# Second layer of a graph network: the one-hot steps begin at each unit's lowest target

**Profiler page.** The page is one execution under the profiler, slowest core; times in us unless marked ns, Lnnn a source line. Parts: engine busy times, 40 slices in busy tenths (PEclk is TensorE's granted clock), DMA queues, the critical chain, the costliest instruction groups (busy, mean ns, idle before and its releaser), DMA issues.

```text
span 2755.7 us, 72892 instructions
## 1 busy us (share of the span) xinstructions
PE 1997.1 (72%) x22372; PEld 1592.0 (58%) x22373; DVE 1783.2 (65%) x4138; ACT 1012.2 (37%) x1975; POOL 1458.3 (53%) x1390
## 2 busy tenths in 40 slices
PE   4566665337777777777766789988898888888880
PEld 1334443225666666656644567777777777777770
DVE  6989877337677677777689945555555555555545
ACT  1227876225555555554434522222222212111110
POOL 5678878866666666676357644333333333332300
PEclk7777877569889899898967689999989989888975
DMA  5222222152011111111046521111111100000019
GB/s 223 34 33 36 37 37 36 25 156 79 23 24 24 23 23 24 23 24 23 13 156 203 189 54 36 35 35 30 33 29 29 29 29 27 28 26 27 25 35 341
DMA packets 150568, 159.58 MB, mean 58 GB/s; under 512 B 41466, under 2 KB 117386, under 8 KB 150506
## 3 DMA queue, kind: packets, MB, share of 16 engines
q1 hardware_dynamic: 82728, 90.94, 10.3%
q0 software_dynamic: 52608, 42.08, 8.5%
q10 hardware_dynamic: 15170, 25.85, 2.5%
HBM read 103.85 MB, written 54.91 MB: 58 GB/s over the span
## 4 chain that ended last, share of the span: by engine, by line
PE 39%; DVE 19%; issue 17%; POOL 10%; DVEq 8%; DMA 5%; ACT 1%; SPq 0%; ACTq 0%; POOLq 0%
PE p_out L911 13%; PE p_sum L934 12%; PE p_sum L845 8%; POOL rows L531 5%; POOL message_sums L542 4%; PE coefficients L902 4%; DVE edge_stats L1170 2%; DVEq L1326 2%; DMA message_sums<-tile_sums,sum_rows 2%; DVE weighted L1336 2%; DVEq L1404 2%; DVE edge_stats L1155 1%; DVE node_table L1326 1%; DVE cen L1089 1%; DVE node_table L1183 1%
## 5 line engine op out<-in xcount | busy, mean ns | idle before, releaser
L579 POOL DMA_INDIRECT rows<-h_rows,gather_rows x392 | 370.0, 944 | 676.3 <-PE p_tr L895 573.9
L531 POOL DMA_INDIRECT rows<-in_x,sorted_gather_rows x576 | 557.8, 968 | 246.9 <-issue 169.5
L845 PE MATMUL p_sum<-msg_hi,weighted 128*128 128x65 bf16 x2704 | 396.9, 214 | 178.4 <-DVE node_table L1326 115.1
L934 PE MATMUL p_sum<-msg_hi,same 128*128 128x64 bf16 x2344 | 362.0, 211 | 125.2 <-issue 86.3
L845 PEld LDWEIGHTS p_sum<-msg_hi,weighted 128*128 x2704 | 281.5, 104 | 214.8 <-issue 208.2
L845 PE MATMUL p_sum<-msg_mid,weighted 128*128 128x64 bf16 x2704 | 397.4, 211 | 0.0
L845 PE MATMUL p_sum<-msg_lo,weighted 128*128 128x64 bf16 x2704 | 396.5, 207 | 0.0
L911 PEld LDWEIGHTS p_out<-wpair,weighted 128*128 128x128 f32 x3136 | 378.3, 198 | 18.3 <-issue 5.7
L1398 DVE TENSOR_TENSOR weighted<-coefficients,hT 128x2048 f32<-128x2048 f32 x98 | 224.6, 2292 | 246.2 <-PE coefficients L902 242.4
L911 PE MATMUL p_out<-wpair,weighted 128*128 128x64 f32 x3136 | 372.3, 279 | 1.2 <-ACT msg_lo L718 1.2
L934 PE MATMUL p_sum<-msg_mid,same 128*128 128x64 bf16 x2344 | 360.4, 206 | 0.0
(11 more groups left out here) (211 smaller groups left out, 3800.4 us busy)
## 6 DMA issues: line engine op xcount, KB each, us to landing
segment_types<-in_edge_type SPq DMA_DIRECT2D x97, 192.0 KB, 2.7
message_sums<-weighted ACTq DMA_DIRECT2D x13, 980.0 KB, 15.4
node_table<-message_sums SPq DMA_DIRECT2D x6, 2080.0 KB
x_rows<-weighted SPq DMA_DIRECT2D x48, 256.0 KB
h_rows<-hb SPq DMA_DIRECT2D x48, 256.0 KB
weighted<-x_rows SPq DMA_DIRECT2D x48, 256.0 KB
out<-weighted ACTq DMA_DIRECT2D x48, 256.0 KB
rows<-in_x,sorted_gather_rows POOLq DMA_INDIRECT x576
```

Of the source, the lines that this page charges most:

```text
L531: pool.indirect_dma_start(out=rows[b][:, u, e, :], out_offset=None, in_=x[:, :], in_offset=bass.IndirectOffsetOnAxis(ap=place, axis=0)).th ...
L579: pool.indirect_dma_start(out=rows1[b][:, u, :], out_offset=None, in_=h1_dram[:, :], in_offset=bass.IndirectOffsetOnAxis(ap=gidx[:, 0, t:t ...
L845: m = mm(step_sum[:, ds(half, 1), r, 0:w].rearrange("p k w -> p (k w)"), hot[:, ds(half, 1), at:at + P].rearrange("p k n -> p (k n)"), par ...
L934: m = mm(step1[:, ds(half, 1), r, :].rearrange("p k w -> p (k w)"), hot1[:, ds(half, 1), at:at + P].rearrange("p k n -> p (k n)"), part[b] ...
```

**Timings so far.**

| | before |
|---|---|
| median of 3 runs | 2764.88 us (2758.11 to 2770.69) |
| profiled execution, its own time | 2757.49 us |
| span of its profile | 2755.7 us |
| PE busy | 1997.1 us (72%) |
| DVE busy | 1783.2 us (65%) |
| POOL busy | 1458.3 us (53%) |
| mean granted clock of PE, share of full | 0.841 |
| from 1600 to 2600 us: PE busy | 878.8 us of 1000 |
| from 1600 to 2600 us: DVE busy | 538.4 us of 1000 |

**Task.**

```python
dst = jnp.minimum((50000 * uniform(key, (50000,)) ** 2.0).astype(int32), 49999)
o = jnp.argsort(dst); src = src[o]; dst = dst[o]

h = relu(layernorm(x))
x = x + L0(h)                       # first layer: pair MLP with a gate, mean by src
h = relu(layernorm(x))
# second layer
seg = dst * 32 + etype
agg_rel = segment_sum(h[src], seg, 50000 * 32).reshape(50000, 32, 64)
agg = einsum('nrf,rb->nbf', agg_rel, coeff).reshape(50000, 8 * 64)
x = x + relu(agg @ W.reshape(8 * 64, 64) + h_bias + h @ loop_weight)
```

**Patch.** A step's window of 512 nodes no longer is a group of the table. It begins at the unit's lowest target, rounded down to a multiple of 4, so a unit whose targets span at most the window takes one step. The targets are made relative to that start once, early on. Row p of the sums still is row p of the table: the window begins at some row of one group and goes on from row 0 of the next, so the compared numbers are read from a doubled iota at an offset. The add to the table becomes two adds of all 128 rows, to the group and to the one behind it, each multiplied by a column of zeros and ones that says which rows belong there; the table gets a 99th group for it. The step table, the constants and two small tiles' places change with it.

```diff
@@ -76,8 +76,13 @@
         minus = sb("minus_ident", [P, P], BF16)
         iota512 = sb("iota512", [P, GN], F16)
         iota16 = sb("iota16", [P, RT], F16)
+        iota_round = sb("iota_round", [P, R, 2 * P], F16)
         group_base = sb("group_base", [P, NG])
+        rows_from = sb("rows_from", [P, P])
         diff = sb("column_less_row", [P, P])
+        rows_to = diff
         row_i = sb("row_i", [P, 1], I32)
         relp_i = sb("relation_of_row_i", [P, 1], I32)
         relp = sb("relation_of_row", [P, 1])
@@ -86,7 +91,8 @@
-        T = sb("node_table", [P, NG, R, W])
+        T = sb("node_table", [P, NG + 1, R, W])
         t_flat = T[:, :, :, :].rearrange("p g r w -> p (g r w)")
         kept_hot = t_flat.bitcast(F16)[:, 0:RS * KEYS]
@@ -202,8 +208,7 @@
         wpair = sb("wpair", [P, QB, D])
         loop2 = sb("loop2", [P, P])
-        bias3 = sb("bias3", [3 * RELS, D])
-        bias3r = sb("bias3r", [3 * RELS, D])
+        bias3, bias3r = (hb[b][0:3 * RELS, 0, :] for b in range(2))
         bias3b = [sb(f"bias3b{k}", [3 * RELS, D], BF16) for k in range(3)]
         bias_part = sb("bias_part", [3 * RELS, D], BF16)
         one_each = sb("one_of_each_third", [3 * RELS, P], BF16)
@@ -283,6 +288,8 @@
         ends_ready = sem("tile_ends_ready")
         ends_turned = sem("tile_ends_turned")
         table_ready = sem("step_table_ready")
+        lows_spread = sem("lowest_targets_spread")
+        node_based = sem("targets_based")
         h1_stored = [sem(f"h1_stored{b}") for b in range(2)]
         h1_turned = sem("h1_turned")
         h1_copied = sem("h1_copied")
@@ -376,7 +383,7 @@
             _, (low0, low1, before, count0, count1, first) = nc.values_load_multi_w_load_instructions(
                 step_tab[0:1, ds(s * 8, 6)], engines=[engine], min_val=0, max_val=NU * NG, skip_runtime_bounds_check_because=BOUNDS)
-            return (low0, low1), (count0, count1), (first, first + count0), (before, low0 + count0 - 1)
+            return (low0, low1), (count0, count1), (first, first + count0), (before, low0 + (count0 - 1) * P)
         def over_sorted(eng, body):
             over(eng, body, RS, 2, 2, 4)
@@ -512,6 +519,8 @@
             g.iota(dump[:, :], [[0, 1]], base=N, channel_multiplier=1,
                    allow_small_or_imprecise_dtypes=True).then_inc(consts, 1)
             g.iota(iota512[:, :], [[1, R], [R, P]], base=0, channel_multiplier=0,
+                   allow_small_or_imprecise_dtypes=True).then_inc(consts, 1)
+            g.iota(iota_round[:, :, :], [[1, R], [0, 2], [R, P]], base=0, channel_multiplier=0,
                    allow_small_or_imprecise_dtypes=True).then_inc(consts, 1)
             g.iota(iota16[:, :], [[1, RT]], base=0, channel_multiplier=0,
                    allow_small_or_imprecise_dtypes=True).then_inc(consts, 1)
@@ -799,6 +808,9 @@
                     if q == 0:
                         pe.wait_ge(bases_ready, 1)
                         pe.wait_ge(table_ready, 1)
+                        mm(rank_bank[3][:, 0:NU], ones32[:, :], end_f[0], start=True, stop=True).then_inc(lows_spread, 1)
+                    if q == 3:
+                        pe.wait_ge(node_based, 1)
                     wait(pe, ranks_read, q - 3)
                     bank = rank_bank[q % 4][:, 0:KEYS]
                     add(bank, tri[:, :], kept(q), start=True)
@@ -977,7 +989,7 @@
                 done_count[0] += 1
                 dve.wait_ge(own, done_count[0])
-            dve.wait_ge(consts, 6)
+            dve.wait_ge(consts, 7)
             done(v.tensor_scalar(relp_i[:, :], row_i[:, :], RELS - 1, None, ALU.bitwise_and))
             done(v.tensor_copy(relp[:, :], relp_i[:, :]))
             v.tensor_scalar(tril[:, :], diff[:, :], 0.0, None, ALU.is_lt).then_inc(made, 1)
@@ -988,9 +1000,12 @@
             v.memset(eps[:, :], EPS).then_inc(wprep, 1)
             v.tensor_scalar(tri[:, :], diff[:, :], 0.0, None, ALU.is_gt)
             v.tensor_scalar(ident16[:, :], diff[:, :], 0.0, None, ALU.is_equal)
+            v.tensor_scalar(rows_from[:, :], diff[:, :], 0.0, None, ALU.is_le)
+            v.memset(T[:, NG, :, :], 0.0)
             done(v.memset(one_column[:, :], 0.0))
             v.memset(one_column[:, P - 1:P], 1.0)
-            v.tensor_scalar(minus[:, :], diff[:, :], 0.0, -1.0, ALU.is_equal, ALU.mult)
+            done(v.tensor_scalar(minus[:, :], diff[:, :], 0.0, -1.0, ALU.is_equal, ALU.mult))
+            done(v.tensor_scalar(rows_to[:, :], diff[:, :], 0.0, None, ALU.is_gt))
             v.memset(ones16[:, :], 1.0)
             v.memset(ones32[:, :], 1.0)
             v.memset(zero16[:, :], 0.0)
@@ -1128,26 +1143,41 @@
                 low, count, first = end_f
                 one_row = g_flat[1][0:1, 0:NU]
+                last = g_flat[1][0:1, NU:2 * NU]
                 units = end_i.rearrange("o (s u) -> o s u", u=2)
                 done(v.memset(one_row, 1.0))
-                for k, (end, op) in enumerate(((low, ALU.min), (count, ALU.max))):
-                    dve.wait_ge(ends_turned, k + 1)
-                    done(v.tensor_reduce(end, pk[k][0:1, 0:NT].rearrange("o (n u) -> o n u", u=UT), AX.X, op))
-                    done(v.tensor_copy(end_i, end))
-                    done(v.tensor_scalar(end_i, end_i, 9, None, ALU.arith_shift_right))
-                    done(v.tensor_copy(end, end_i))
-                    if k == 0:
-                        done(v.tensor_copy(tab[:, :, 0:2], units))
-                        done(v.tensor_copy(tab[:, 0:1, 2:3], units[:, 0:1, 0:1]))
-                    else:
-                        done(v.tensor_copy(tab[:, 1:ES, 2:3], units[:, 0:ES - 1, 1:2]))
+                dve.wait_ge(ends_turned, 1)
+                done(v.tensor_reduce(low, pk[0][0:1, 0:NT].rearrange("o (n u) -> o n u", u=UT), AX.X, ALU.min))
+                done(v.tensor_copy(end_i, low))
+                done(v.tensor_scalar(end_i, end_i, 2, None, ALU.arith_shift_right))
+                done(v.tensor_copy(low, end_i))
+                done(v.tensor_copy(tab[:, :, 0:2], units))
+                done(v.tensor_copy(tab[:, 0:1, 2:3], units[:, 0:1, 0:1]))
+                dve.wait_ge(ends_turned, 2)
+                done(v.tensor_reduce(count, pk[1][0:1, 0:NT].rearrange("o (n u) -> o n u", u=UT), AX.X, ALU.max))
+                done(v.scalar_tensor_tensor(out=count, in0=low, scalar=-float(R), in1=count, op0=ALU.mult, op1=ALU.add))
+                done(v.tensor_copy(end_i, count))
+                done(v.tensor_scalar(end_i, end_i, 9, None, ALU.arith_shift_right))
+                done(v.tensor_copy(count, end_i))
+                done(v.scalar_tensor_tensor(out=last, in0=count, scalar=float(P), in1=low, op0=ALU.mult, op1=ALU.add))
+                done(v.tensor_copy(end_i, last))
+                done(v.tensor_copy(tab[:, 1:ES, 2:3], units[:, 0:ES - 1, 1:2]))
                 done(v.tensor_copy(step_tab[:, ES * 8:ES * 8 + 1], end_i[:, NU - 1:NU]))
-                done(v.scalar_tensor_tensor(out=count, in0=count, scalar=1.0, in1=low, op0=ALU.add, op1=ALU.subtract))
+                done(v.tensor_scalar(low, low, float(R), None, ALU.mult))
+                done(v.tensor_scalar(count, count, 1.0, None, ALU.add))
                 done(v.tensor_copy(tab[:, :, 3:5], count.rearrange("o (s u) -> o s u", u=2)))
                 done(v.tensor_tensor_scan(first, one_row, count, 1.0, ALU.mult, ALU.add))
                 done(v.tensor_copy(step_tab[:, ES * 8 + 4:ES * 8 + 5], first[:, NU - 1:NU]))
                 done(v.tensor_tensor(first, first, count, ALU.subtract))
                 v.tensor_copy(tab[:, :, 5:6], first.rearrange("o (s u) -> o s u", u=2)[:, :, 0:1]).then_inc(table_ready, 1)
+            def base_targets():
+                dve.wait_ge(lows_spread, 1)
+                targets = node[1][:, 0:NT].rearrange("p (n u) -> p n u", u=UT)
+                v.tensor_tensor(targets, targets,
+                                rank_bank[3][:, 0:NU].rearrange("p (n o) -> p n o", o=1).broadcast_to([P, NU, UT]),
+                                ALU.subtract).then_inc(node_based, 1)
             def row_sums(s, b, i):
                 dve.wait_ge(gathered[b], 2 * 16 * TG * (i + 1))
@@ -1263,6 +1293,7 @@
                     sums_of_four()
                 if slot == RANKS[0]:
                     bases()
+                    base_targets()
                 for q in share(RANKS, slot):
                     rank_of(q)
                     if q > 0:
@@ -1399,25 +1430,33 @@
                                 hT[b][:, :].rearrange("p (o e) -> p o e", o=1).broadcast_to([P, QB, SE]),
                                 ALU.mult).then_inc(g_ready, 1)
-            def add_step1(half, g):
-                tg = T[:, ds(g, 1), :, 0:D].rearrange("p g r w -> p (g r) w")
-                return v.tensor_tensor(tg, tg, step1[:, ds(half, 1), :, :].rearrange("p k r w -> p (k r) w"), ALU.add)
+            def add_step1(half, at):
+                g = dve.snap((at >> 7).with_bounds(min_val=0, max_val=NG - 1))
```

(18 more changed lines are left out.)

**Effect.** Faster: a run takes 7.6% less time than it did.

The changed kernel takes 2558.12 us (median of 4 runs, 2552.93 to 2567.02) against 2767.55 us before: a ratio of 0.9243, 95% interval 0.9222 to 0.9264, or 209 us less. The profiled executions, 2757.49 and 2560.64 us, are 197 us apart.

What follows compares the result with a forecast made beforehand. The prediction took TensorE (PE) to set the second layer's pace, busy 88% from 1600 to 2600 us. Its terms: 2765 - 184 (removed rounds) + 18 (15 layer, 3 start) = 2599 us; predicted 2600 us, range 2565 to 2655.

Steps and rivals of the forecast that it cites:

- The main cause: Second layer, TensorE's path: 293 steps fall to an estimated 201; 92 second rounds at 2.0 us each save 184 us.
- A round's price: A unit's loop on TensorE: a second round begins 2.01 us after the first, 0.75 us of it unexplained TensorE idle.
- the term for VectorE: Second layer: two adds, slower compare and more registers mostly fit in VectorE's waits; late one-hots allowed 15 us.
- the 3 us allowed for it: Start of the kernel: the constants and the step table were allowed 3 us of added time.
- The other side: Registers ahead of one-hots and adds delay each of 201 steps 1.1 us on TensorE's path: 2802 us; chance of slower 0.03.

**Why the prediction was right in direction and too small.**

**The main cause stands: 93 second and third rounds of a unit's loop are gone, at about 2.0 us of TensorE's path each.** A round is one step. The forecast put 293 steps down to 201 and 92 x 2.0 = 184 us; the trace after has 200 steps. Cut at the starts of the 98 weighings, one a segment, the layer has 97 turns. An undisturbed turn takes 8.82 us with two rounds, 10.83 us with three and 12.9 us with four, so a third round costs 2.01 us and a third and a fourth 4.08 us. Before, 48 turns had three rounds and 22 had four; after, one has three. That is 91 rounds and 48 x 2.01 + 22 x 4.08 - 2 = 184 us; the other two lie behind the last weighing. With one round a unit in the kernel before, and its VectorE work kept, it took 2545.1 us, 0.917 of its time, with 8.80 us a two-round turn against 8.82 us in the changed kernel. A round's price was read rightly as the distance of two rounds' first matmuls: the 1.2 us of matmuls alone would have given 92 x 1.2 = 110 us.

**The step that failed is the term for VectorE.** The forecast allowed 15 us in the layer for the second add, a slower compare and more register work. There was nothing: a turn with two rounds takes 8.82 us, 8.83 before. The compare did not become slower (406 ns against 416). With the second add left out the changed kernel took 2558.5 us, the same. Units of one round leave VectorE 3.3 us of idle time a turn even after the change (322 us ahead of 98 weighings and the adds, with what register work lies in them).

**A term was missing: TensorE's clock.** Before, granted clocks of 0.88 to 0.91 in the layer's second half showed that turns with further rounds ran partly at 1.2 GHz. Turns of three rounds took 10.8, 11.8 or 13.5 us, and in the longest the messages took 6.93 us, against 3.68 us in another turn; the turns were 18 us too long in all. After, the clock is 1.00 from 1640 to 2440 us and these turns are gone; with one round a unit in the kernel before it is 1.00 too. The forecast named no clock at all and so gave the change no credit for it, though the stretch from 2000 to 2600 us showed it. The Trainium skill, "TensorE: Matmul & The Clock Gate", section "A second HAM failure mode: psum-queue depth-cycling", tells of a kernel whose short idles between groups of matmuls swing the clock between its levels. The trace agrees: the longest of TensorE's own pauses ahead of a step's weights in the layer before was 1.0 us, and the clock fell all the same. That the pauses between rounds are what lowered it is argued and not shown by itself. With the windows put back to the groups' borders, the rounds were again 293 and the pauses up to 2.2 us, and the clock fell to 0.60; no run changed the pauses alone.

The account of the profiled executions: 184 us of rounds and 18 us of clock, less 4 us that the first two turns grew by, are the 198 us of the turns; the start is 2.8 us later, close to the 3 us allowed for it, and the tail behind the last weighing 1.9 us shorter. The 4 us are hardly the change's: the second of those turns took 6.5 us before, at a granted clock of 0.95, and 10.6 us at 0.50 after, but 10.6 us too with the rounds alone taken from the kernel before. All this is 31 of the 41 us between the forecast sum of 2599 us and the measured 2558 us: 15 + 18 - 4 and 2 at the start and end. The other 10 us come from the medians, which are 209 us apart where the profiled pair is 197 us apart, on a base of 2768 us where the forecast had 2765; no trace here says where they lie.

**The other side, that register work ahead of one-hots and adds holds TensorE up, was a real mechanism, but not at this number of rounds.** With only the windows put back to the groups' borders, so that 293 rounds met the change's longer VectorE work, the kernel took 2953 us, 1.064 of the time before. From one round's compare to the next VectorE then needed 2.76 us, against the 2.06 us of TensorE's round; second rounds waited for one-hots, and the clock fell to 0.60. Without the second add, at 2.31 us a round, it still took 2899 us.

Most of that loss came through the clock, by an estimate from the turns. Priced at its own quickest turns (8.82, 11.2 and 14.2 us, the last at a granted clock of 0.85 to 0.87), the kernel of 2953 us would need about 1086 us for its 97 turns, some 45 us more than the turns of before priced in the same way; it took 1247 us. So the longer VectorE round by itself was worth some 45 us, and some 160 us lie in turns that ran long at the lower clock, where the kernel before had 18 us. No run held the clock to measure either alone. The change is only good as a whole: the longer step is paid for by units that have one.

**What to carry to other kernels.**

Price a removed loop round by the distance between the first instructions of two rounds on the engine that sets the pace, idle time included, and look at that engine's granted clock in the same stretch: rounds that go away, and the short pauses between them, may give the clock back too. Work added on another engine was free here where units had one round, and not where that engine's own round (2.31 and 2.76 us) was longer than the pace (2.06 us); compare the two round lengths, register work included, for units of one round and of several separately, for the answer can differ by hundreds of microseconds.

**What the runs showed of the hardware.**

VectorE's loop has a price that no instruction's duration shows. From one round's compare to the next, with one add in both, VectorE takes 1.98 us in the kernel before and 2.31 us with the change's loop. Of these 0.33 us the longer add is 0.06; the rest is time in which the trace shows no instruction of VectorE. The code has the change's register work there, but no run changed that work alone.

TensorE's clock fell although the engine never stood still for long: its longest pause ahead of a step's weights was 1.0 us in the kernel before and 2.2 us with the borders put back. In the kernel before, busy 86 to 88% of each stretch of 200 us from 2000 to 2600, it was granted 0.88 to 0.91; with the borders put back, busy 87 to 88% from 2000 to 2400, 0.72 and 0.60; with one round a unit, busy 92%, 1.00. At the low clock the same work fills more of the time (messages of 3.68 us took 6.93 us), so a busy share near that of before hides the fall: the granted clock has to be read beside it.

Time at the lower level was not always lost. In the kernel before, 27 of the 40 turns with rounds that it reached were no more than 0.3 us over an undisturbed turn; where it fell on the messages, these took 6.93 us instead of 3.68.
